# A two-layer mixer on one core: head in order of arrival, second group's bias row and exponential earlier, last mixing weights later, sums between x1 additions

## The chip, the cores and the metric

The kernel runs on 1 core of one Trainium2 chip. The metric is the device time of one execution in microseconds (us). A second number is the span, from the first to the last instruction of the core in the profiled execution.

## The reference, cut to what matters

The input `x` is (64, 32, 512): 64 batch elements, 32 channels, 512 columns. Two layers add to it one after the other:

```python
# layer 0: channels mixed per batch element, then a gated low-rank linear layer
h = gelu(cond @ W0 + b0); h = gelu(h @ W1 + b1)
att = softmax(h @ W2 + b2)                                  # (64, 8)
a = einsum('boi,bih->boh', einsum('bk,koi->boi', att, weight), x) + (att @ bias_k)[:, :, None]
x = x + a @ base_w.T + base_b + 2 * top-2-of-8 gated lora_B(lora_A(a))
# layer 1: a grouped convolution of 9 taps along the 512 columns, then a gated low-rank layer
c = conv(x, weight, groups=4, pad=4) + (cond @ c_weight.T)[:, :, None] + fside[None, :, None]
x = x + top-2-of-4 gated B(A(c))
```

All matrix products are wanted to fp32 accuracy.

## The kernel before, in words

**Tiling.** The 2048 rows (64 x 32) are four groups of 512 rows (`G` = 4); a group is four tiles of 128 rows (`TG` = 4); the 512 columns are four chunks of 128 (`DC` = 4). Everything is held transposed: a chunk is [128 columns, 512 rows].

**Products in parts.** A large product is made from rounded parts. ACT makes the high part of an operand (a copy into fp32r: `x_high`, `base_high`, `sums_high`, `x1_high`, `z_high`). POOL or DVE makes the low part, the operand minus its high part (`x_low`, `base_low`, `sums_low`, `x1_low`, `z_low`). TensorE (PE) then multiplies high by high, high by low and low by high (`hi_lo`, lines 1013 to 1015). So each operand passes ACT and then POOL or DVE before PE may use it.

**The engines.** Every engine has its own program, written out by hand in its order, and semaphores tie them: `wait_ge` holds the engine, and with it all that stands behind in its program. There is no scheduler.

**The head.** PE starts with filler matmuls (`keep_busy`, line 1006), the small net for `att`, the column sums of the first low-rank weights (`LGS`, line 1263), the first low-rank logits of group 0 (`x_logits`, line 1027), the base product of group 0 chunk by chunk (`x_base(0, t, (c,))`), the column sums of the base weights (`BSUM`, line 1292) and their turn into a column (`WSUM`, line 1300), then `x_first(1, ...)`, group 1's first product.

**A group's layer 0.** `x_first` and `x_base` give the products before mixing, `mix_logits` the gate logits, DVE the gates (`route0`), PE turns the gated part (`turn_lw`). `make_y(i)` mixes and adds the low-rank part chunk by chunk. DVE adds the bias row (`bias_x`, line 764) and makes `x1`, the layer's result (`make_x1`, line 770): chunk c of `x1` needs chunk c of `make_y`.

**A group's layer 1.** DVE makes sums of even and odd columns of `x1` (`sums`, line 831), ACT and DVE their parts. `project(p, t)` multiplies tile t of group p by three sets of shifted weights; ACT copies one product out (`s_out`, line 482), DVE adds it to the two others (`z_full`, lines 783 and 786), ACT makes the high part (`z_high`, 488 and 491), POOL the low part (`z_low`, 368 and 372). `taps(p)`, 27 matmuls, waits for the even half of `z_low(p, 3)` (semaphore `ze_lo` at 4(p+1)) before its first matmul. DVE then makes the gates (`route1`), PE turns (`turn_mw`) and multiplies (`experts1`).

**The loop.** For i = 1 and 2 PE's order is `make_y(i)`, `project(i-1, 0..3)`, `x_first(i+1, 0)`, `x_first(i+1, 1)`, `taps(i-1)`, the rest of `x_first(i+1)`, and so on. On POOL the same stage is `x_low(i+1, 0..3)` (line 363), then for each tile `z_low(i-1, t)` and `x1_low(i, t)` (line 379); for i = 1 `context(0)` (line 356) stands between. On ACT it is `x_high(i+1, 0..3)` (line 453), then for each tile `s_out`, `z_high`, `x1_high`. `x_high(2, 0)` stands behind `sums_high(0, 3)`, and so behind DVE's `sums(0, 3)`.

```python
                if n < G:
                    for c in range(DC):
                        x_low(n, c)
                    if i == 1:
                        pool.wait_ge(ctx_ok, 1)
                        pool.wait_ge(pjsum_ok, 1)
                        pool.wait_ge(mix_ok, BT * G)
                        context(0)
                    for t in range(TG):
                        z_low(p, t)
                        x1_low(i, t)
                    bias_rows(n)
```

Of the kernel before, what the change touches and what calls it, by code (L numbers as in the profile page):

```python
# [44 lines left out]
def two_layer_mixer(nc: bass.Bass, xT, early, wrep, lgw, wT, lbT, az, tapw, b1T, side, out):  # L45
    with ExitStack() as ctx:
# [60 lines left out]
        row_w = sb("row_w", [1, D])  # L107
# [38 lines left out]
        zl = sb("zl", [P, TG, TAPS, PJ], F32R)  # L146
        mwT = sb("mwT", [P, TOK], F32R)
# [4 lines left out]
        ud = x1_flat[:, 0, 2 * TOK:2 * TOK + 2 * NO].rearrange("p (h e) -> p h e", h=2)  # L152
# [43 lines left out]
        HID, ATT, LGS, BSUM, WSUM = 7, 6, 5, 1, 1  # L196
# [3 lines left out]
        ctx_b = ps[:, 6, NB:2 * NB]  # L200
# [9 lines left out]
        def lg_cols(t):  # L210
# [6 lines left out]
        in_base = [sem(f"in_base{c}") for c in range(DC)]  # L217
        xT_in = [[sem(f"xT_in{a}{c}") for c in range(DC)] for a in range(2)]
# [3 lines left out]
        attb_mm, attT_mm, attT_ok, prod_ok, agg_ok, mix_ok, mixb_mm, mixb_ok, obc_ok, obc_hi, obc_lo = (  # L222
            sem(n) for n in ("attb_mm", "attT_mm", "attT_ok", "prod_ok", "agg_ok", "mix_ok",
# [4 lines left out]
        lgsum_mm, lgsum_ok, bsum_mm, bsum_ok, wsum_mm, wsum_ok, brow_mm, xb_ok, ctx_mm, ctx_ok, pjsum_mm, pjsum_ok, pj_ctx_ok = (  # L228
            sem(n) for n in ("lgsum_mm", "lgsum_ok", "bsum_mm", "bsum_ok", "wsum_mm", "wsum_ok", "brow_mm", "xb_ok", "ctx_mm", "ctx_ok",
# [54 lines left out]
        def _(sp):  # L284
# [45 lines left out]
        def _(pool):  # L330
# [55 lines left out]

            pool.wait_ge(in_early, 16)
            pool.wait_ge(attT_ok, 1)
            bias_rows(0)
            pool.wait_ge(in_az, 16)  # L390
            nc.gpsimd.tensor_tensor(ue[:, :, :], az_s[:, 0, :, :], az_s[:, 1, :, :], ALU.subtract).then_inc(dif_ok, 1)
            pool.wait_ge(base_lo, DC)
            pool.wait_ge(base_hi, DC)
            nc.gpsimd.tensor_tensor(ud, az_s[:, 0, :, PJ:NE], az_s[:, 1, :, 0:NO], ALU.subtract).then_inc(dif_ok, 1)
            shifted_low(1, sw_l[:, :, :], az_s[:, 1, :, :], sw_h[:, :, :])
            pool.wait_ge(lb_lo, 1)
            for c in range(DC):
                x_low(1, c)
# [3 lines left out]
            shifted_low(3, vw_l[:, :, :], ud, vw_h[:, :, :])  # L402
            bias_rows(1)
# [40 lines left out]
        def _(act):  # L444
# [91 lines left out]
            def base_high(c):  # L536
# [7 lines left out]
                                 bias=early_s[:, A_B0:A_B0 + 1]).then_inc(h1_ok, 1)  # L544
            act.wait_ge(h2_mm, 1)
# [30 lines left out]
            act.wait_ge(dif_ok, 2)
            nc.scalar.activation(vw_h[:, :, :], ud, ACT.Copy).then_inc(suv_hi, 1)
            gate_exp(0, gate0, dif0_ok, ex0_ok)
            act.wait_ge(bsum_mm, 1)
            nc.scalar.activation(row_w[:, :], ps[0:1, BSUM, :], ACT.Copy).then_inc(bsum_ok, 1)  # L580
            for c in range(DC):
                x_high(1, c)
            for t in range(TG):
                p0_out(0, t)
            lwT_high(0)
            act.wait_ge(in_tap, 16)
# [3 lines left out]
            for g in range(1, G):  # L590
                mix_place(g)
            for t in range(TG):
                xa_out(1, t)
            bias_high(1)
            act.wait_ge(pjsum_mm, 1)
            nc.scalar.activation(pj_sum[:, :], psum_b, ACT.Copy).then_inc(pjsum_ok, 1)
            for t in range(TG):
                x1_high(0, t)
            gate_exp(1, gate0, dif0_ok, ex0_ok)
            p0_out(1, 0)  # L600
            p0_out(1, 1)
            p0_out(1, 2)
            lwT_high(1)
            p0_out(1, 3)
            for t in range(TG):
                sums_high(0, t)
            for i in range(1, G - 1):
# [3 lines left out]
                for t in range(TG):  # L611
                    s_out(p, t)
                    z_high(p, t)
                    x1_high(i, t)
                sums_high(i, 0)
# [65 lines left out]
        def _(dve):  # L681
# [47 lines left out]

            def logits(i, t):  # L730
# [26 lines left out]
            def bias_x(i, c):  # L757
# [96 lines left out]

            dve.wait_ge(att_mm, 1)
# [8 lines left out]
            for c in range(DC):  # L864
                x_low(c)
            base_low(0)
            dve.wait_ge(attb_mm, 1)
            dve.wait_ge(in_wrep, 16)
            mix_sum(1, prods[0], 0, TG)
            base_low(1)  # L870
            base_low(2)
            base_low(3)
            dve.wait_ge(mixb_mm, 1)
            dve.wait_ge(ctx_mm, 1)
# [4 lines left out]
            dve.wait_ge(in_side, 16)  # L879
            for j in range(BT):  # L880
                rows = slice(j * C, (j + 1) * C)
                last = nc.vector.tensor_scalar(ctxbias[rows, :], ctx_b[rows, j:NB:BT],
                                               side_s[rows, S_FS:S_FS + 1], None, ALU.add)
            last.then_inc(ctx_ok, 1)
            dve.wait_ge(lgw_hi, 1)
            minus(xw_l[:, :, 0:LG], lgw_s[:, :, :], xw_h[:, :, 0:LG]).then_inc(lgw_lo, 1)
# [555 lines left out]
```

## Time and profile before

| what | value |
|---|---|
| runs of the kernel before | 179.70 and 242.11 us, median 210.9 us |
| profiled execution | 180.72 us |
| its span | 179.0 us |
| PE busy | 173.0 us of the span |
| DVE, ACT, POOL busy | 127.3, 83.2, 84.2 us |

The median of two runs is the point midway between them. The profile is of one execution near the lower run. A row of the timeline gives start, duration, engine, line, operation, output and inputs, and in brackets the idle time before it and what ended it; rows of one kind that follow each other are merged. Starts are in us from the start of the span.

### The profile page before, as it was taken

To read this page: it belongs to the slowest core of one execution; us is meant where nothing else is said; L and a number is where in the kernel's file an instruction comes from. 1 tells how busy PE (TensorE), PEld (TensorE's weight loads), DVE (VectorE), ACT (ScalarE), POOL (GpSimd) and SP (SyncE) were. 2 spreads that over 40 slices of the span, in tenths; PEclk is the share of its full clock that TensorE was granted. 3 is DMA by queue.
4 is the path that set the end of the run, shared out by engine and by line. 5 is a ranking of instruction groups with operands and counts; after the bars stand their busy time and mean duration, and the time that the engine had idled before them with its cause. 6 is when DMAs were issued, how large, how long until landed. Compare 5 with 4: busy or idle time off the path is not lost.

```text
span 179.0 us, 3145 instructions
## 1 busy us (share of the span) xinstructions
PE 173.0 (97%) x1127; PEld 162.4 (91%) x1127; DVE 127.3 (71%) x271; ACT 83.2 (47%) x193; POOL 84.2 (47%) x86
## 2 busy tenths in 40 slices
PE   7999999999999999999999999999999999999990
PEld 7998888988997799999989999999899999999980
DVE  1159999988976943897998334987998863277661
ACT  3657747851634457624225176443224564136141
POOL 8024605993073979951007389830005787056000
PEclk9999999999999999999999999999999999999998
DMA  5999000004200330000023000000041000000336
GB/s 167 279 397 393 35 0 2 0 5 151 84 0 4 105 131 0 4 0 0 0 106 134 0 0 4 0 0 0 4 162 72 2 5 0 0 0 0 121 117 234
DMA packets 6639, 12.16 MB, mean 68 GB/s; under 512 B 736, under 2 KB 1632, under 8 KB 6624
## 3 DMA queue, kind: packets, MB, share of 16 engines
q1 hardware_dynamic: 6192, 11.57, 18.4%
q10 hardware_dynamic: 432, 0.39, 0.7%
q8 instruction: 9, 0.15, 0.4%
q14 instruction: 6, 0.05, 0.1%
HBM read 7.77 MB, written 4.19 MB: 67 GB/s over the span
## 4 chain that ended last, share of the span: by engine, by line
PE 93%; DVE 3%; ACT 1%; issue 1%; POOL 0%; ACTq 0%; DVEq 0%; POOLq 0%
PE ps L1013 22%; PE ps L1015 21%; PE ps L1014 21%; PE ps L1105 7%; PE ps L1006 3%; PE ps L1027 2%; PE ps L1044 2%; PE ps L1201 2%; PE ps L1202 2%; PE ps L1087 1%; PE ps L1263 1%; PE ps L1213 1%; PE ps L1292 1%; PE ps L1116 1%; DVE xsl L715 1%; DVE xT_s L764 1%
## 5 line engine op out<-in xcount | busy, mean ns | idle before, releaser
L1013 PE MATMUL ps<-xw_h,xTh 128*128 128x264 f32 (+1 forms) x96 | 30.4, 317 | 0.0
L1014 PE MATMUL ps<-xw_l,xTh 128*128 128x264 f32 (+1 forms) x96 | 29.9, 311 | 0.0
L1015 PE MATMUL ps<-xw_h,xTl 128*128 128x264 f32 (+1 forms) x96 | 29.8, 310 | 0.0
L363 POOL TENSOR_TENSOR xTl<-xT_s,xTh 128x512 fp32r<-128x512 f32 x12 | 15.2, 1298 | 24.1 <-ACT xTh L453 16.9
L368 POOL TENSOR_TENSOR zl<-outb,zh 128x340 fp32r<-128x340 f32 x15 | 14.4, 960 | 14.8 <-ACT zh L488 7.8
L783 DVE TENSOR_TENSOR outb<-ps,s_sb 128x340 f32<-128x340 f32 x16 | 8.2, 511 | 16.8 <-PE ps L1015 12.5
L379 POOL TENSOR_TENSOR x1Tl<-x1T,x1Th 128x512 fp32r<-128x512 f32 x12 | 16.0, 1348 | 8.5 <-DVE lw L743 8.5
L1105 PEld LDWEIGHTS ps<-mixT,xp 128*128 128x128 f32 x128 | 16.4, 191 | 2.3 <-DVE x1T L770 1.1
L1014 PEld LDWEIGHTS ps<-xw_l,xTh 128*128 128x128 f32 x96 | 18.1, 188 | 0.1
L1013 PEld LDWEIGHTS ps<-xw_h,xTh 128*128 128x128 f32 x96 | 18.1, 188 | 0.1
L1015 PEld LDWEIGHTS ps<-xw_h,xTl 128*128 128x128 f32 x96 | 18.1, 188 | 0.0
L1105 PE MATMUL ps<-mixT,xp 128*128 128x128 f32 x128 | 17.2, 277 | 0.3 <-DVE x1T L770 0.3
L488 ACT ACTIVATE zh<-outb 128x340 fp32r<-128x340 f32 x16 | 7.8, 489 | 17.1 <-DVE outb L783 12.4
L770 DVE SCALAR_TENSOR_TENSOR x1T<-ps,side_s,xT_s 128x512 f32<-128x512 f32 x16 | 12.0, 748 | 4.2 <-PE ps L1015 3.6
L379 POOL TENSOR_TENSOR xTl<-x1T,xTh 128x512 fp32r<-128x512 f32 x4 | 6.0, 1500 | 16.9 <-ACT xTh L511 16.9
L764 DVE SCALAR_TENSOR_TENSOR xT_s<-ps,sum_w,xT_s 128x512 f32<-128x512 f32 x16 | 11.7, 744 | 1.8 <-PE ps L1116 1.8
L476 ACT ACTIVATE xp<-ps 128x384 f32<-128x384 f32 x12 | 5.9, 490 | 14.3 <-PE ps L1015 14.2
L372 POOL TENSOR_TENSOR zl<-outb,zh 128x272 fp32r<-128x272 f32 x15 | 11.9, 796 | 0.0
L831 DVE TENSOR_TENSOR xs<-x1T 128x256 f32<-128x256 f32 x12 | 10.7, 909 | 0.6
L482 ACT ACTIVATE s_sb<-ps 128x340 f32<-128x340 f32 x16 | 7.1, 442 | 8.6 <-PE ps L1015 8.4
L496 ACT ACTIVATE ex<-dif 128x32 f32<-128x32 f32 (+1 forms) x8 | 1.8, 220 | 18.7 <-DVE dif L698 18.7
L351 POOL TENSOR_TENSOR xs<-attT,early_s 8x512 f32<-8x512 f32 x4 | 4.2, 1040 | 11.5 <-ACT attT L554 7.3
(229 smaller groups left out, 511.4 us busy)
## 6 DMA issues: line engine op xcount, KB each, us to landing
xT_s<-in_xT_dram SPq DMA_DIRECT2D x16, 256.0 KB, 4.2
out_dram<-outb SPq DMA_DIRECT2D x12, 256.0 KB, 2.2
x1T<-in_wT_dram SPq DMA_DIRECT2D x4, 256.0 KB, 6.2
x1T<-in_az_dram SPq DMA_DIRECT2D x1, 680.0 KB, 7.5
outb<-in_tapw_dram SPq DMA_DIRECT2D x1, 576.0 KB, 9.0
out_dram<-x1T SPq DMA_DIRECT2D x2, 256.0 KB, 2.5
lgw_s<-in_lgw_dram SPq DMA_DIRECT2D x1, 272.0 KB, 3.4
x1T<-in_lbT_dram SPq DMA_DIRECT2D x1, 256.0 KB, 7.6
```

The source lines that it names most:

```text
L363: nc.gpsimd.tensor_tensor(lo[:, c, :], xT_s[:, g % 2, c, :], hi[:, c, :].bitcast(F32), ALU.subtract).then_inc(x_lo, 1)
L368: nc.gpsimd.tensor_tensor(zl[:, t, 0:QE, :].rearrange("p k e -> p (k e)"), zf[:, t % 2, 0:NE], zh[:, t, 0:QE, :].bitcast(F32).rearrange("p ...
L372: nc.gpsimd.tensor_tensor(zl[:, t, QE:TAPS, :].rearrange("p k e -> p (k e)"), zf[:, t % 2, NE:NE + NO], zh[:, t, QE:TAPS, :].bitcast(F32). ...
L379: nc.gpsimd.tensor_tensor(lo, full, hi.bitcast(F32), ALU.subtract).then_inc(x1_lo, 1)
L764: nc.vector.scalar_tensor_tensor(out=xT_s[:, i % 2, c, :], in0=ps[:, BROW[i], :], scalar=sum_w[:, c:c + 1], in1=xT_s[:, i % 2, c, :], op0= ...
L770: nc.vector.scalar_tensor_tensor(out=x1T[:, i % 2, c, :], in0=ps[:, Y[c], :], scalar=side_s[:, S_BB + c:S_BB + c + 1], in1=xT_s[:, i % 2, ...
L783: nc.vector.tensor_tensor(zf[:, t % 2, 0:NE], ps[:, ring(t, "U"), 0:NE], s_sb[:, t % 2, :], ALU.add).then_inc(ze_ok, 1)
L831: nc.vector.tensor_tensor(full, even, odd, ALU.add).then_inc(xs_ok, 1)
L1013: nc.tensor.matmul(dst, sh, mh, start=start and c == 0, stop=False)
L1014: nc.tensor.matmul(dst, sh, ml, start=False, stop=False)
L1015: last = nc.tensor.matmul(dst, sl, mh, start=False, stop=stop and c == n - 1)
L1105: nc.tensor.matmul(ps[:, Y[c], cols(t)], p0[:, t, cols(c)], mixer(i, t), start=t == 0, stop=False)
```

## The change

1. **DMAs.** SP issues the first group's x and the base weights alternately, then group 1's x, then a second copy of the base weights laid out by output column (`wrow`, four DMAs of 256 KB, new input), then `az` and `side`. `tapw` and `b1T` wait until the sums of `wrow` are made, since they share its place.
2. **Column sums.** `BSUM` and `WSUM` leave PE: ACT copies `wrow` onto itself with an accumulator that gives `sum_w`. The sums of `lgw` and `az` are added up over chunks on POOL first, so that PE needs one fp32 matmul instead of four for each. The first moves behind `x_base(0, t, (1,))`.
3. **Head in order of arrival.** ACT makes `x_high(0, c)` and `base_high(c)` alternately, DVE their low parts; `x_logits` goes chunk by chunk; `x_base` of chunk 0 stands before the logits of chunks 1 to 3. Fillers are 2, 2, 2 and 3 instead of 4, 4 and 2.
4. **Moved to later or earlier.** `ctxbias` moves from DVE to ACT and to after `make_y(0)`; group 1's bias row to between `x_base(1, 1)` and `x_base(1, 2)`; group 1's exponential and the shifted weights on ACT and POOL move; the last group's mixing weights (`mix_late`) go from the head to between the `z_full` of i = 1.
5. **Sums between x1 additions.** On DVE `sums(0, 2)` and `sums(0, 3)` move behind `make_x1(1, 1)` and `make_x1(1, 2)`.
6. **POOL's loop.** For i = 1 and 2 `z_low(i-1, 0)` moves between `x_low(i+1, 1)` and `x_low(i+1, 2)`, and `context(0)` behind `z_low(0, 2)`.

The core of the diff:

```diff
@@ sync @@
             for c in range(DC):
                 load_xT(0, c)
-            sp.dma_start(side_s[:, :], side).then_inc(in_side, 16)
+                sp.dma_start(wT_s[:, c, :], wT[:, c, :]).then_inc(in_base[c], 16)
             for c in range(DC):
-                sp.dma_start(wT_s[:, c, :], wT[:, c, :]).then_inc(in_base[c], 16)
-            sp.dma_start(az_s, az).then_inc(in_az, 16)
+                load_xT(1, c)
             sp.dma_start(lbT_s, lbT).then_inc(in_lb, 16)
             for c in range(DC):
-                load_xT(1, c)
+                sp.dma_start(wrow_s[:, c, :], wrow[:, c, :]).then_inc(in_wrow[c], 16)
+            sp.dma_start(az_s, az).then_inc(in_az, 16)
+            sp.dma_start(side_s[:, :], side).then_inc(in_side, 16)
+            sp.wait_ge(wsum_ok, DC)
@@ gpsimd @@
                 if n < G:
-                    for c in range(DC):
-                        x_low(n, c)
-                    if i == 1:
-                        pool.wait_ge(ctx_ok, 1)
-                        pool.wait_ge(pjsum_ok, 1)
-                        pool.wait_ge(mix_ok, BT * G)
-                        context(0)
+                    x_low(n, 0)
+                    x_low(n, 1)
+                    z_low(p, 0)
+                    x_low(n, 2)
+                    x_low(n, 3)
                     for t in range(TG):
-                        z_low(p, t)
+                        if t:
+                            z_low(p, t)
+                        if i == 1 and t == 2:
+                            pool.wait_ge(ctx_ok, 1)
+                            pool.wait_ge(pjsum_ok, 1)
+                            pool.wait_ge(mix_ok, BT * (G - 1))
+                            context(0)
                         x1_low(i, t)
@@ scalar @@
+            for c in range(DC):
+                act.wait_ge(in_wrow[c], 16)
+                nc.scalar.activation(wrow_s[:, c, :], wrow_s[:, c, :], ACT.Copy,
+                                     accum_out=sum_w[:, c:c + 1]).then_inc(wsum_ok, 1)
@@ tensor @@
-            for c in range(DC):
-                last = nc.tensor.matmul(ps[:, LGS, 0:LG], ones[:, :], lgw_s[:, c, :], start=c == 0, stop=c == DC - 1)
-            last.then_inc(lgsum_mm, 1)
             keep_busy(4, 2)
-            x_logits(0, (0,))
+            x_logits(0)
...
+            pe.wait_ge(xl_ok, 2)
+            pe.wait_ge(lgt_ok, 1)
+            nc.tensor.matmul(ps[:, LGS, 0:LG], ones[:, :], lgw_t[:, 2, :], start=True, stop=True).then_inc(lgsum_mm, 1)
...
-            for n, part in enumerate((base_h, base_l)):
-                for c in range(DC):
-                    last = nc.tensor.matmul(ps[:, BSUM, :], ones_r[:, :], part[:, c, :],
-                                            start=n + c == 0, stop=n == 1 and c == DC - 1)
...
-            for c in range(DC):
-                last = nc.tensor.matmul(ps[:, WSUM, c:c + 1], row_w[0:1, cols(c)], ones[0:1, 0:1], start=True, stop=True)
```

**Three places in the instruction orders.** PE in the head, before (the small net's last matmul is 1260; 1263 are the column sums, 1027 the logits, 1268 and 1271 turn and place `att`):

```order
L1006 MATMUL ps<-ones_r 128x256 x4
L1260 MATMUL ps<-early_s,h2T 64x8
L1263 MATMUL ps<-lgw_s,ones 128x136 x4
L1006 MATMUL ps<-ones_r 128x256 x2
L1027 MATMUL ps<-lgw_s,xT_s 128x136 x4
L1268 MATMUL ps<-ident,att_n 8x64
L1271 MATMUL ps<-att_d,place_r 128x128
L1027 MATMUL ps<-lgw_s,xT_s 128x136 x12
```

The same place in the changed kernel, where fillers are line 1063, logits 1083 and the base product 1070 to 1072:

```order
L1063 MATMUL ps<-ones_r 128x256 x2
L1318 MATMUL ps<-early_s,h2T 64x8
L1063 MATMUL ps<-ones_r 128x256 x2
L1083 MATMUL ps<-lgw_s,xT_s 128x136 x4
L1322 MATMUL ps<-ident,att_n 8x64
L1325 MATMUL ps<-att_d,place_r 128x128
L1063 MATMUL ps<-ones_r 128x256 x3
L1070 MATMUL ps<-xw_h,x1Th 128x512
```

The four matmuls of the column sums are gone from between the net and the logits, and the base product follows the first four logits.

DVE from group 1's gates on, before (831 `sums`, 715 a low part, 764 `bias_x`, 770 `make_x1`):

```order
L831 TENSOR_TENSOR xs<-x1T 128x256 x2
L715 TENSOR_TENSOR lwTl<-ps,lwTh 128x512
L764 SCALAR_TENSOR_TENSOR xT_s<-ps,sum_w,xT_s 128x512
L715 TENSOR_TENSOR xsl<-xs,xsh 128x2x128
L831 TENSOR_TENSOR xs<-x1T 128x256
L715 TENSOR_TENSOR xsl<-xs,xsh 128x2x128
L831 TENSOR_TENSOR xs<-x1T 128x256
L770 SCALAR_TENSOR_TENSOR x1T<-ps,side_s,xT_s 128x512
```

The same stretch now (881 `sums`, 749 a low part, 810 `bias_x`, 816 `make_x1`), from the first `make_x1` of group 1:

```order
L816 SCALAR_TENSOR_TENSOR x1T<-ps,side_s,xT_s 128x512
L749 TENSOR_TENSOR xsl<-xs,xsh 128x2x128
L810 SCALAR_TENSOR_TENSOR xT_s<-ps,sum_w,xT_s 128x512
L816 SCALAR_TENSOR_TENSOR x1T<-ps,side_s,xT_s 128x512
L881 TENSOR_TENSOR xs<-x1T 128x256
L810 SCALAR_TENSOR_TENSOR xT_s<-ps,sum_w,xT_s 128x512
L816 SCALAR_TENSOR_TENSOR x1T<-ps,side_s,xT_s 128x512
L881 TENSOR_TENSOR xs<-x1T 128x256
L816 SCALAR_TENSOR_TENSOR x1T<-ps,side_s,xT_s 128x512
```

The last two `sums` stood before all four `make_x1` of group 1; now they stand behind the second and the third.

POOL at the start of i = 1, before (363 `x_low`, 356 `context`, 368 and 372 the two halves of `z_low`, 379 `x1_low`):

```order
L363 TENSOR_TENSOR xTl<-xT_s,xTh 128x512 x4
L356 TENSOR_TENSOR late<-pj_sum,ctxbias 128x272
L368 TENSOR_TENSOR zl<-outb,zh 128x340
L372 TENSOR_TENSOR zl<-outb,zh 128x272
L379 TENSOR_TENSOR x1Tl<-x1T,x1Th 128x4x128
```

And now (371 `x_low`, 376 and 380 `z_low`, 387 `x1_low`, 364 `context`):

```order
L371 TENSOR_TENSOR xTl<-xT_s,xTh 128x512 x2
L376 TENSOR_TENSOR zl<-outb,zh 128x340
L380 TENSOR_TENSOR zl<-outb,zh 128x272
L371 TENSOR_TENSOR xTl<-xT_s,xTh 128x512 x2
L387 TENSOR_TENSOR x1Tl<-x1T,x1Th 128x4x128
L376 TENSOR_TENSOR zl<-outb,zh 128x340
L380 TENSOR_TENSOR zl<-outb,zh 128x272
L387 TENSOR_TENSOR x1Tl<-x1T,x1Th 128x4x128
L376 TENSOR_TENSOR zl<-outb,zh 128x340
L380 TENSOR_TENSOR zl<-outb,zh 128x272
L364 TENSOR_TENSOR late<-pj_sum,ctxbias 128x272
L387 TENSOR_TENSOR x1Tl<-x1T,x1Th 128x4x128
```

Two `x_low` and the `context` moved from ahead of the first `z_low` to between the first and the last; for i = 2 the two `x_low` move likewise.

## Rows read from the trace of the kernel before

**Rows 1.** The page, part 1: busy time of each engine
```profile
PE 173.0 (97%) x1127; PEld 162.4 (91%) x1127; DVE 127.3 (71%) x271; ACT 83.2 (47%) x193; POOL 84.2 (47%) x86
```

**Rows 2.** Waits of PE: in all, times, longest
```profile
PE ps L1105 <- DVE x1T L770: 0.3, 1, 0.3
```

**Rows 3.** The chain that ended last, in order of time: start, duration, matmul passes
```profile
1.24 2.93 PE ps L1006 x12
...
7.65 2.11 PE ps L1263 x8
...
10.19 0.95 PE ps L1027 x8
...
21.79 1.85 PE ps L1292 x8
...
29.19 0.98 PE ps L1300 x8
...
44.73 0.89 PE ps L1313 x8
```

**Rows 4.** Timeline of PE, milestones of the groups
```profile
38.68 1.05 PE L1105 MATMUL ps<-mixT,xp 128*128 128x128 f32 x8
...
54.92 1.16 PE L1105 MATMUL ps<-mixT,xp 128*128 128x128 f32 x8
...
62.10 0.31 PE L1013 MATMUL ps<-sw_h,xsh 128*128 128x340 f32 x1
...
75.43 0.29 PE L1013 MATMUL ps<-zh,tap_h 128*128 128x272 f32 x1
...
94.19 1.05 PE L1105 MATMUL ps<-mixT,xp 128*128 128x128 f32 x8
...
100.53 0.32 PE L1013 MATMUL ps<-sw_h,xsh 128*128 128x340 f32 x1
...
113.86 0.29 PE L1013 MATMUL ps<-zh,tap_h 128*128 128x272 f32 x1
```

**Rows 5.** Timeline of DVE and ACT ahead of the third group's high parts
```profile
40.47 0.75 DVE L770 SCALAR_TENSOR_TENSOR x1T<-ps,side_s,xT_s 128x512 f32<-128x512 f32 x1
...
57.08 0.43 DVE L831 TENSOR_TENSOR xs<-x1T 128x256 f32<-128x256 f32 x1
...
57.54 0.42 ACT L516 ACTIVATE xsh<-xs 128x256 fp32r<-128x256 f32 x1 [0.45 <-DVE xs L831]
57.86 2.18 ACT L453 ACTIVATE xTh<-xT_s 128x512 fp32r<-128x512 f32 x4
63.24 0.46 ACT L482 ACTIVATE s_sb<-ps 128x340 f32<-128x340 f32 x1 [3.20 <-PE ps L1015]
```

**Rows 6.** Timeline of POOL in both loops
```profile
58.55 5.18 POOL L363 TENSOR_TENSOR xTl<-xT_s,xTh 128x512 fp32r<-128x512 f32 x4 [3.08 <-ACT xTh L453]
63.68 0.65 POOL L356 TENSOR_TENSOR late<-pj_sum,ctxbias 128x272 f32<-128x272 f32 x1
65.37 0.92 POOL L368 TENSOR_TENSOR zl<-outb,zh 128x340 fp32r<-128x340 f32 x1 [1.04 <-ACT zh L488]
...
73.93 1.12 POOL L368 TENSOR_TENSOR zl<-outb,zh 128x340 fp32r<-128x340 f32 x1
...
103.76 0.92 POOL L368 TENSOR_TENSOR zl<-outb,zh 128x340 fp32r<-128x340 f32 x1 [3.73 <-ACT zh L488]
...
112.34 1.10 POOL L368 TENSOR_TENSOR zl<-outb,zh 128x340 fp32r<-128x340 f32 x1
```

**Rows 7.** DVE's sums and POOL's `x1_low` by line: ns min/median/max
```profile
L831 DVE TENSOR_TENSOR xs<-x1T x12: 419/1142/1517, 50.0 to 116.5; 128x256 f32<-128x256 f32 x12
...
L379 POOL TENSOR_TENSOR x1Tl<-x1T,x1Th x12: 1279/1304/1469, 50.2 to 114.3; 128x512 fp32r<-128x512 f32 x12
```

**Rows 8.** Windows: length, busy of each engine (count), granted clock, DMA
```profile
75.43:78.83 3.40, 3.40 (x30) 3.40 (x29) 3.19 (x5) 1.58 (x5) 1.97 (x2) 1.00 0.00 0
...
174.00:179.00 5.00, 0.66 (x6) 0.45 (x4) 1.00 (x2) 0.99 (x3) 0.00 (x0) 0.84 0.61 210
```

More of the change, by code:

```diff
@@ L42, with two_layer_mixer @@
 S_CTX, S_FS, S_BB, S_N = 0, 128, 129, 133
-def two_layer_mixer(nc: bass.Bass, xT, early, wrep, lgw, wT, lbT, az, tapw, b1T, side, out):
+def two_layer_mixer(nc: bass.Bass, xT, early, wrep, lgw, wT, wrow, lbT, az, tapw, b1T, side, out):
     with ExitStack() as ctx:
@@ L195, in two_layer_mixer @@
         RING = (2, 3, 4, 5)
-        HID, ATT, LGS, BSUM, WSUM = 7, 6, 5, 1, 1
+        HID, ATT, LGS = 7, 6, 1
         BROW = (6, 7, 7, 7)
@@ L589, in _ @@
             nc.scalar.activation(b1_h[:, :], b1T_s, ACT.Copy).then_inc(b1_hi, 1)
[L590 to L596, printed above, removed]
+            mix_place(2)
             for t in range(TG):
@@ L599, in _ @@
             gate_exp(1, gate0, dif0_ok, ex0_ok)
+            act.wait_ge(pjsum_mm, 1)
+            nc.scalar.activation(pj_sum[:, :], psum_b, ACT.Copy).then_inc(pjsum_ok, 1)
+            act.wait_ge(in_side, 16)
+            for j in range(BT):
+                rows = slice(j * C, (j + 1) * C)
+                last = nc.scalar.activation(ctxbias[rows, :], ctx_b[rows, j:NB:BT], ACT.Identity,
+                                            bias=side_s[rows, S_FS:S_FS + 1])
+            last.then_inc(ctx_ok, 1)
             p0_out(1, 0)
             p0_out(1, 1)
+            sums_high(0, 0)
             p0_out(1, 2)
             lwT_high(1)
+            sums_high(0, 1)
             p0_out(1, 3)
-            for t in range(TG):
-                sums_high(0, t)
+            sums_high(0, 2)
+            sums_high(0, 3)
             for i in range(1, G - 1):
@@ L878, in _ @@
             last.then_inc(mixb_ok, 1)
[L879 to L886, printed above, removed]
+            x_low(3)
+            base_low(3)
             for t in range(TG):
@@ L911, in _ @@
             route0(1)
+            dve.wait_ge(suv_lo, 3)
             sums(0, 0)
             sums(0, 1)
+            bias_x(1, 0)
             lwT_low(1)
-            bias_x(1, 0)
+            bias_x(1, 1)
             sums_low(0, 0)
+            make_x1(1, 0)
+            sums_low(0, 1)
+            bias_x(1, 2)
+            make_x1(1, 1)
             sums(0, 2)
-            sums_low(0, 1)
+            bias_x(1, 3)
+            make_x1(1, 2)
             sums(0, 3)
-            make_x1(1, 0)
+            make_x1(1, 3)
             sums_low(0, 2)
             sums_low(0, 3)
-            for c in range(1, DC):
-                bias_x(1, c)
-                make_x1(1, c)
             for i in range(1, G - 1):
@@ L933, in _ @@
                     dve.wait_ge(b1_lo, 1)
-                for t in range(TG):
-                    z_full(p, t)
+                z_full(p, 0)
+                if i == 1:
+                    mix_late(0)
+                z_full(p, 1)
+                if i == 1:
+                    mix_late_sum(0)
+                z_full(p, 2)
+                if i == 1:
+                    mix_late(1)
+                z_full(p, 3)
+                if i == 1:
+                    mix_late_sum(1)
+                    dve.wait_ge(agg_ok, MIX_STEPS[G - 1])
                 sums(i, 0)
@@ L1019, in mixer, with x_logits @@
                 return mixT[:, TG * i + t, :, :].rearrange("p j o -> p (j o)")
[L1022 removed]
+            def x_logits(c):
                 pe.wait_ge(in_lgw, 16)
[L1024 to L1030 removed]
+                pe.wait_ge(xT_in[0][c], 16)
+                for t in range(TG):
+                    last = nc.tensor.matmul(ps[:, XLG[t // 2], lg_cols(t)], xT_s[:, 0, c, cols(t)], lgw_s[:, c, :],
+                                            start=c + t % 2 == 0, stop=c == DC - 1 and t % 2 == 1)
+                    if c == DC - 1 and t % 2:
+                        last.then_inc(xl_mm, 1)
             def mix_logits(i, t):
@@ L1320, in _ @@
             x_base(1, 3)
-            bias_row(1)
             for i in range(1, G - 1):
```

190 lines of the change are left out of this document (102 added, 88 removed).

## The prediction

> **What bounds the kernel now.** I read the page's first part, then PE's waits, then the chain in order of time, then the timelines of PE and of POOL. PE is busy 173.0 us of a span of 179.0 [rows 1]. Of its waits only one lies inside the work, 0.3 us in `make_y` of group 1 [rows 2]; the rest is the start and the writing out at the end. So the end is set by the sum of PE's matmuls, and each matmul taken away is a gain as long as PE's operands come as much earlier. The reader should therefore look at who stands just ahead of PE. In the first loop stage `taps(0)` starts at 75.43 [rows 4], and the half of `z_low` that it waits for ends at 73.93 + 1.12 = 75.05 [rows 6]: 0.38 us of slack. In the second stage it is 113.86 against 112.34 + 1.10 = 113.44: 0.42 us. POOL is busy for only 47% of the span [rows 1], but in these two stretches it works without a gap and is nearly as late as PE. A faster PE meets POOL there.
>
> **The sum against which execution.** The rows are of the execution of 180.72 us, span 179.0; 1.7 us lie around the span and I leave them. It is 30 us below the median of 210.9, which is the midpoint of 179.70 and 242.11. Nothing in the trace explains 242, so my numbers stand beside 179.70 and 180.72.
>
> **The head.** PE's work [rows 3]:
> - Column sums of `lgw`: eight passes in 2.11 become two. Passes of the same form take 0.95/8 = 0.12 in line 1027, so 0.24: a saving of 1.87.
> - The eight passes of 2.11 ran at 0.26 each, those 2.5 us later at 0.12: the clock came up between them, and that is seen from the pace alone. Eight passes of the logits now stand at that earlier place. I price them at the slow pace: 2.11 - 0.95 = 1.16 lost. The other end is 0, if the pace has already risen.
> - `BSUM` 1.85 and `WSUM` 0.98 go. The sums of `az` go from eight passes in 0.89 to two: 0.67 saved.
> - Ten fillers become nine: 2.93/12 = 0.24 saved.
>
> Sum: 1.87 - 1.16 + 1.85 + 0.98 + 0.67 + 0.24 = 4.45. What replaces them lies elsewhere. The four ACT copies with accumulator are not in this trace. The nearest row is a copy of the same size, 2.18 for four [rows 5]; with nothing for the accumulator that is the lower end, and twice that, 4.4, the upper. I take 3, near the row. They stand behind group 0's last copies out and feed only `bias_x(0, 0)`, which waits for the bias row behind `x_first(1)`; even 4.4 fits in that work. If that cover were gone, the excess over it would be lost. The four new DMAs bring 1 MB ahead of `az`; `az` is used on POOL only after `x_low(1)`, and `tapw` only before the first `z_full`. I cost all these at nothing. By order of arrival the first base product could start later than its operands, or sooner: I allow -1 to +1.5 us for the head.
>
> So `make_y(1)` starts at 54.92 - 4.45 = 50.47. Before, it took 62.10 - 54.92 = 7.18; in the next group, without DVE work in the way, 100.53 - 94.19 = 6.34 [rows 4]. The new order on DVE lets `make_x1(1, c)` follow its chunk, so I take 6.34, a further 0.84. `project(0, 0)` is at 56.81 and PE would reach `taps(0)` at 56.81 + (75.43 - 62.10) = 70.14, 5.29 earlier than before.
>
> **The first loop stage.** Moving the sums has a price. `x_high(2)` on ACT stands behind `sums_high(0, 3)`. That needs `sums(0, 3)`, which now stands behind `make_x1(1, 2)`. In `make_y(0)` the addition starts 40.47 - 38.68 = 1.79 after the start of its chunk [rows 4, 5]. Chunk 2 starts 2 x 6.34/4 = 3.17 after 50.47, so `make_x1(1, 2)` is at 55.43 and ends 0.75 later, 56.18. ACT takes up the sum 0.46 after its start and `x_high(2)` follows 0.32 later [rows 5]: 56.96, where it was 57.86. So ACT gains 0.9 where PE gains 5.3. The four `x_high` take 2.18, so `s_out(0, 0)` comes at 59.14 (its operand is ready near 58). From `s_out` to `z_low(0, 0)` it was 65.37 - 63.24 = 2.13 [rows 5, 6], of which a half us was a wait on PE; I keep 2.13: 61.27. From there to the half that frees `taps(0)` was 75.05 - 65.37 = 9.68 without a gap. Now two `x_low` at 5.18/4 = 1.29 and `context` at 0.65 stand in between: 9.68 + 2.59 + 0.65 = 12.92, so 74.19. PE waits 74.19 - 70.14 = 4.05 and `taps(0)` starts 1.24 us earlier than before instead of 5.29. The mixing weights put between the `z_full` (four DVE instructions) fit into DVE's waits there and cost nothing; PE would wait for them only if POOL were early.
>
> **The second loop stage.** Before, POOL had 3.73 us idle ahead of `z_low(1, 0)`, with all four `x_low(3)` done [rows 6]. Two of them now follow it: 113.44 + 2.59 = 116.03 against 113.86, a wait of 2.17. Beside DVE's sums POOL's `x1_low` goes from 1.28 to 1.47, and DVE's sums from 0.42 to 1.14 at the median [rows 7]. The chain now reaches further into these sums: three POOL instructions more at 0.1 to 0.2, I take 0.3 and allow 0 to 1.2. The loss is 2.47.
>
> By the Trainium skill's page SBUF — State Buffer, section Who interferes with whom, a DVE instruction with two SBUF inputs and a GpSimd one that reads SBUF exclude each other for the whole instruction, so that POOL would wait a whole DVE sum, 0.43, three times: the loss would be 3.5 and the time 182.9. The rows agree that both slow down, but POOL by 0.19 and not by 0.43.
>
> **The sum.** 180.72 - 4.45 - 0.84 + 4.05 + 2.47 = 181.95; I say 181.9. The gain of the head is real and is given back in two waits before `taps`. The third stage has POOL's old order and keeps its time.
>
> **Rivals.**
> - PE stays fed. The whole 5.29 is kept: 175.4. For it: POOL's 47%, and PE's almost unbroken work. Against it: slacks of 0.38 and 0.42 in rows, on an engine that works in order.
> - Only the first stage binds, the second finds room: 180.72 - 1.24 = 179.5. For it: the 3.73 idle us ahead of `z_low(1, 0)`. Against it: the `x_low` now stand behind it, where there is no idle time.
> - Slower: the clock falls in the wait before `taps(0)`. At the end of the trace PE works 0.66 us of the last 5.00 and the granted clock averages 0.84 there [rows 8], so it does fall to the lower of its two levels (1.2 for 2.4 GHz) when PE stands. In the stretch of `taps(0)`, 3.40 us, PE was at 1.00 [rows 8]; at half pace it would take 6.80: 181.95 + 3.40 = 185.3, or 183.6 if half of it is slow. It decides if the clock falls before POOL frees `taps(0)`, 4.05 us after PE has stopped. For it: 4 us of idle PE. Against it: no wait of that length occurs inside this trace, so nothing shows that the fall comes in time.
>
> The Trainium skill's page TensorE: Matmul & The Clock Gate, section HAM oscillation — how this bites in real kernels, says that a wait between bursts of matmuls can put the clock back so that each burst starts slow. By that rule the third rival is the forecast and the time is 183.6 to 185.3; the last five us of the trace agree with it, the inside of the trace has no case.
>
> **How the numbers follow.** Two per cent of 180.72 is 3.6 us, about what a measurement can tell here: below 177.1 is faster, above 184.3 slower. The forecast, two waits, has 0.50; with the head's -1 to +1.5 and contention up to +0.9 it runs from 180.5 to 184.0. PE fed: 0.12. One stage only: 0.16. Clock: 0.22, of which somewhat over half lies above 184.3. Faster is the first rival and a little of the second, 0.13; slower the larger part of the third and the forecast's edge, 0.16; the same 0.71. For eight in ten I leave out most of the first rival and the upper part of the third: 178.0 to 184.8.
>
> **What would show it.** PE's waits should have two new rows, both ended by POOL's `z_low` (line 376), near 4 and near 2.5 us; PE busy should fall by about 4.5, not the span. `make_y(1)` should start near 50.5 and `x_high(2)` near 57. If `make_y(1)` starts after 52, the head's sum is wrong. If PE's first wait is under 2 us, the chain over `sums(0, 3)` was priced too long. If the second is missing, the order on POOL didn't matter and the first rival's side is right. Matmuls of `taps(0)` at twice their pace would show the clock.

## The result, and the profile after

The changed kernel takes 186.86 us (median of 11 runs, 185.00 to 187.69), the kernel before 180.07 us (median of 10; its single run of 242.11 was not seen again). The ratio is 1.037 with a 95% interval of 1.032 to 1.041: slower, where 181.9 and "the same" had been forecast. The profiled execution is one of 187.62 us; before it was one of 180.72.

The page of the changed kernel, part 1, and the two rows of part 2 that show PE (40 slices of the span, tenths):

```profile
PE 172.9 (93%) x1098; PEld 162.4 (87%) x1098; DVE 127.3 (68%) x267; ACT 86.8 (47%) x204; POOL 89.2 (48%) x90
...
PE   7999999999999991899999999499999999999990
...
PEclk9999999999999999579999999789999999999997
```

Against [rows 1] PE has 29 instructions less and is busy for just as long. Its row has a slice at 1 and a slice at 4 in the middle of the work, and in the slices there and behind them the granted clock is down, to 5 and to 7. PE's waits (in all, times, longest) name who was late, where [rows 2] had one wait of 0.3:

```profile
PE ps L1070 <- POOL zl L376: 7.3, 2, 4.8
PE ps L1063 <- POOL ones_r L341: 1.2, 1, 1.2
```

The timeline of PE at the milestones of [rows 4], and the matmul that follows the first `taps`:

```profile
50.43 1.23 PE L1162 MATMUL ps<-mixT,xp 128*128 128x128 f32 x8
...
56.94 0.32 PE L1070 MATMUL ps<-sw_h,xsh 128*128 128x340 f32 x1
...
70.04 0.28 PE L1071 MATMUL ps<-xw_l,xTh 128*128 128x264 f32 x1
70.16 0.28 PE L1072 MATMUL ps<-xw_h,xTl 128*128 128x264 f32 x1
75.19 0.56 PE L1070 MATMUL ps<-zh,tap_h 128*128 128x272 f32 x1 [4.75 <-POOL zl L376]
...
81.42 0.28 PE L1070 MATMUL ps<-xw_h,xTh 128*128 128x264 f32 x1
...
119.20 0.56 PE L1070 MATMUL ps<-zh,tap_h 128*128 128x272 f32 x1 [2.58 <-POOL zl L376]
...
124.07 0.28 PE L1070 MATMUL ps<-xw_h,xTh 128*128 128x264 f32 x1
```

`make_y(1)` starts 4.49 earlier than in [rows 4], `project(0, 0)` 5.16 earlier, and `taps(0)` only 0.24 earlier: that is all that is left of the head's gain at that point. Then `taps(0)` takes 81.42 - 75.19 = 6.23 where it took 3.40, and `taps(1)` 124.07 - 119.20 = 4.87. Windows over the two waits and the two `taps` (length, busy of PE, PEld, DVE, ACT, POOL, granted clock, DMA):

```profile
70.44:75.19 4.75, 0.00 (x0) 0.03 (x1) 4.28 (x5) 3.16 (x10) 4.75 (x6) 0.93 0.00 0
75.19:81.42 6.23, 6.23 (x28) 6.23 (x28) 2.69 (x4) 0.42 (x1) 3.22 (x3) 0.50 0.01 3
116.46:119.20 2.74, 0.15 (x3) 0.03 (x1) 2.64 (x3) 0.94 (x3) 2.74 (x4) 0.95 0.00 0
119.20:124.07 4.87, 4.87 (x27) 4.87 (x28) 2.69 (x4) 0.42 (x1) 3.22 (x3) 0.68 0.02 3
```

During the first wait POOL is busy without a gap. The clock falls towards its end, and the whole of `taps(0)` runs at 0.50, which is 1.2 of 2.4 GHz; in [rows 8] the same stretch was at 1.00.

Where the 6.90 us between the two profiled executions lie (a start that PE was ready for is the start of the matmul ahead plus 0.12, the distance of the two starts at 70.04 and 70.16):

| stretch | before | after | difference |
|---|---|---|---|
| start to `project(0, 0)` | 62.10 | 56.94 | -5.16 |
| to where PE is ready for `taps(0)` | 13.33 | 13.34 | +0.01 |
| wait ahead of `taps(0)` | 0 | 4.91 | +4.91 |
| `taps(0)` | 3.40 | 6.23 | +2.83 |
| to where PE is ready for `taps(1)` | 35.03 | 35.03 | 0 |
| wait ahead of `taps(1)` | 0 | 2.75 | +2.75 |
| `taps(1)` | 3.40 | 4.87 | +1.47 |
| the rest | 63.46 | 63.55 | +0.09 |

Two waits that give back the whole gain and 2.5 more, and 4.30 of slow matmuls. The chain behind the first wait, on ACT, DVE and POOL, to be laid beside [rows 5, 6]:

```profile
56.81 0.42 ACT L537 ACTIVATE xsh<-xs 128x256 fp32r<-128x256 f32 x1 [1.23 <-DVE xs L881]
57.14 2.18 ACT L474 ACTIVATE xTh<-xT_s 128x512 fp32r<-128x512 f32 x4
59.23 0.43 ACT L503 ACTIVATE s_sb<-ps 128x340 f32<-128x340 f32 x1
```
```profile
60.63 0.73 DVE L768 TENSOR_TENSOR above<-att_last,wrep_s 128x512 f32<-128x512 f32 x1
...
65.33 0.68 DVE L768 TENSOR_TENSOR above<-att_last,wrep_s 128x512 f32<-128x512 f32 x1
```
```profile
60.97 1.18 POOL L376 TENSOR_TENSOR zl<-outb,zh 128x340 fp32r<-128x340 f32 x1 [0.15 <-ACT zh L509]
...
62.84 2.56 POOL L371 TENSOR_TENSOR xTl<-xT_s,xTh 128x512 fp32r<-128x512 f32 x2
65.34 1.82 POOL L387 TENSOR_TENSOR x1Tl<-x1T,x1Th 128x512 fp32r<-128x512 f32 x1
...
71.76 0.82 POOL L364 TENSOR_TENSOR late<-pj_sum,ctxbias 128x272 f32<-128x272 f32 x1
72.55 1.46 POOL L387 TENSOR_TENSOR x1Tl<-x1T,x1Th 128x512 fp32r<-128x512 f32 x1
73.97 1.08 POOL L376 TENSOR_TENSOR zl<-outb,zh 128x340 fp32r<-128x340 f32 x1
```

From `z_low(0, 0)` to the half that frees `taps(0)` it is 73.97 + 1.08 - 60.97 = 14.08, where [rows 6] gave 9.68. The two `x_low` and `context` in between are 2.56 + 0.82 of it; `z_low` takes 1.18 and an `x1_low` 1.82 just where DVE's first products of `mix_late` run.

### The profile page after: what moved, and what is told of

Same layout as the page of the kernel before. It is cut to its first block, busy times and chain, and to the rows that moved or that the text cites. A ratio compares the mean times of both kernels' runs of the same rounds, so it can differ in the third digit from the quotient of the medians.

```text
span 185.9 us, 3106 instructions
## 1 busy us (share of the span) xinstructions
PE 172.9 (93%) x1098; PEld 162.4 (87%) x1098; DVE 127.3 (68%) x267; ACT 86.8 (47%) x204; POOL 89.2 (48%) x90
## 4 chain that ended last, share of the span: by engine, by line
PE 77%; POOL 14%; ACT 3%; issue 2%; DVE 2%; ACTq 0%; DVEq 0%; POOLq 0%
PE ps L1070 18%; PE ps L1072 17%; PE ps L1071 17%; PE ps L1162 6%; POOL zl L376 4%; POOL x1Tl L387 4%; PE ps L1063 3%; POOL xTl L371 3%; PE ps L1083 3%; POOL zl L380 3%; PE ps L1100 2%; PE ps L1259 2%; PE ps L1260 1%; ACT xTh L474 1%; PE ps L1143 1%
## 5 line engine op out<-in xcount | busy, mean ns | idle before, releaser
L371 POOL TENSOR_TENSOR xTl<-xT_s,xTh 128x512 fp32r<-128x512 f32 x12 | 16.3, 1376 | 32.9 <-ACT xTh L474 28.4
L387 POOL TENSOR_TENSOR x1Tl<-x1T,x1Th 128x512 fp32r<-128x512 f32 x12 | 17.0, 1430 | 3.9 <-DVE lw L789 3.9
L1070 PE MATMUL ps<-zh,tap_h 128*128 128x272 f32 x27 | 10.0, 370 | 7.3 <-POOL zl L376 7.3
L1070 PEld LDWEIGHTS ps<-zh,tap_h 128*128 128x128 f32 x27 | 7.0, 259 | 7.7 <-issue 7.7
```

The lines of the kernel that those rows point to most:

```text
L371: nc.gpsimd.tensor_tensor(lo[:, c, :], xT_s[:, g % 2, c, :], hi[:, c, :].bitcast(F32), ALU.subtract).then_inc(x_lo, 1)
L387: nc.gpsimd.tensor_tensor(lo, full, hi.bitcast(F32), ALU.subtract).then_inc(x1_lo, 1)
L1070: nc.tensor.matmul(dst, sh, mh, start=start and c == 0, stop=False)
```

## The experiments

**The two orders, one at a time and together.** Theory A: the order on POOL and the order of the sums on DVE make the waits, and the waits lower the clock. Three runs take the changed kernel and restore one order or both. (Line numbers in the rows shift by a few with each edit; the names stay.)

Both orders as before:

```diff
@@ gpsimd @@
-                    x_low(n, 0)
-                    x_low(n, 1)
-                    z_low(p, 0)
...
+                    for c in range(DC):
+                        x_low(n, c)
+                    if i == 1:
...
+                        context(0)
@@ vector @@
+            sums(0, 2)
+            sums_low(0, 1)
+            sums(0, 3)
             make_x1(1, 0)
-            sums_low(0, 1)
             bias_x(1, 2)
             make_x1(1, 1)
-            sums(0, 2)
             bias_x(1, 3)
             make_x1(1, 2)
-            sums(0, 3)
             make_x1(1, 3)
```

> The changed kernel with DVE's sums(0, 2) and sums(0, 3) back ahead of group 1's make_x1, and POOL's four x_low and the context back ahead of z_low(i-1, 0); the head stays changed. Theory A (the two orders make the waits, the waits lower the clock): the head's 4.5 us stay, x_high(2) near 53.4, PE waits under 1 us ahead of taps(0) and not at all ahead of taps(1), no stretch of taps at 0.50 of the clock; time near 180.1 - 4.5 = 175.6 (175 to 177). Rival H (the new head or its later loads cost the loops something): a wait or slow matmuls remain and the time stays above 182.

Measured: 177.33 us, 0.984 of before (0.978 to 0.990). One wait of 1.34 us is left ahead of `taps(0)`, none ahead of `taps(1)`, and the clock holds behind it:

```profile
71.37:74.80 3.43, 3.43 (x27) 3.43 (x28) 3.13 (x5) 1.09 (x3) 2.19 (x2) 1.00 0.03 5
```

So 9.5 of the changed kernel's time come from these two orders, and the new head is a gain: the interval lies below 1, if not wholly below 0.98. The moves that make up the new head were made together in every run, so what each of them is worth was not tested. H falls; A's 175.6 was 1.7 too low, mostly by that wait.

POOL's order alone as before (the first hunk above):

> The changed kernel with only POOL's old order. Theory A: the wait ahead of taps(1), 2.74 us, and the 1.47 us that its taps took longer are gone, 4.2; in the first stage x_high(2) stays near 57.1, four x_low and the context are done near 64, and 9.7 us later taps(0) is free, near 73.7 instead of 75.05, so 1.3 less wait: 186.9 - 4.2 - 1.3 = 181.3 (180.5 to 182.5). Rival (the second wait comes from something other than the two x_low): over 184.

Measured: 182.30 us. The second wait is gone. The first is 4.32, only 0.43 less where A had 1.3 less: all four `x_low` and `context` now stand ahead of `z_low(0, 0)`, start late, and the four `x_low` take 5.95 for 5.18; the chain behind them takes 10.42 for 9.68:

```profile
57.08 5.95 POOL L371 TENSOR_TENSOR xTl<-xT_s,xTh 128x512 fp32r<-128x512 f32 x4 [5.20 <-ACT xTh L470]
63.00 0.63 POOL L364 TENSOR_TENSOR late<-pj_sum,ctxbias 128x272 f32<-128x272 f32 x1
63.60 0.91 POOL L376 TENSOR_TENSOR zl<-outb,zh 128x340 fp32r<-128x340 f32 x1
```

DVE's order alone as before (the second hunk):

> The changed kernel with only DVE's old order of the sums. Theory A: x_high(2) comes near 53.4, but z_low(0, 0) hangs on project(0, 0) and s_out(0, 0), near 59, so it starts near 60.8 as now, and the two x_low and the context behind it still cost what they cost: taps(0) free near 74.9, wait 3.5 to 4.5, second stage unchanged: 186 to 187. Rival D (ACT's late x_high(2) sets the first wait, as the prediction worked it out): taps(0) is free 3 to 4 us earlier and the clock falls less: 181 to 183.5.

Measured: 185.61 us, waits of 4.11 and 2.59. `x_high(2)` is 4.2 earlier (52.94), but POOL then idles 3.70 us for `z_low(0, 0)`, which hangs on `project(0, 0)` and `s_out`, and the chain behind it is as long as ever:

```profile
53.63 2.52 POOL L371 TENSOR_TENSOR xTl<-xT_s,xTh 128x512 fp32r<-128x512 f32 x2 [2.20 <-ACT xTh L474]
59.85 1.36 POOL L376 TENSOR_TENSOR zl<-outb,zh 128x340 fp32r<-128x340 f32 x1 [3.70 <-ACT zh L509]
```

So this run's rival D falls, which was the prediction's own reading of the first wait: with `x_high(2)` 4.2 earlier the wait shrinks by 0.64. From `project(0, 0)` to the end of the span this execution saves 1.9, and 1.4 of it are slow matmuls (`taps(0)` takes 4.85 for 6.23). Put together, by the medians: undoing the sums' order is worth 1.25 us with POOL's new order, less than executions of one kernel differ by (last section), and 5.0 with its old one. Two paths lead to `taps(0)`, and shortening one leaves the other.

**The same two orders on the kernel before.** POOL's order alone, with the old head:

```diff
-                    for c in range(DC):
-                        x_low(n, c)
...
+                    x_low(n, 0)
+                    x_low(n, 1)
+                    z_low(p, 0)
+                    x_low(n, 2)
+                    x_low(n, 3)
...
+                        if i == 1 and t == 2:
...
+                            context(0)
                         x1_low(i, t)
```

> The kernel before with only POOL's new order. Theory A (the two x_low and the context now stand in the chain of z_low in either stage): waits of about 2.9 and 2.4 us ahead of taps(0) and taps(1), and the clock falls in or after them for 1 to 2.8 us more each: 180.0 + 5.3 + 2 to 4.5 = 187.3 to 189.8. Rival R (the order binds only once the head is faster): no wait over 0.5 us, 180 to 181.

Measured: 190.06 us, 1.051 of before (1.046 to 1.056), waits of 3.4 and 2.6 us, and a time just above A's range. R falls: the order binds with the slow head too, and costs 9.5 us by itself.

The sums moved, with the old head and POOL's old order:

```diff
             bias_x(1, 0)
             sums_low(0, 0)
+            make_x1(1, 0)
+            sums_low(0, 1)
+            bias_x(1, 1)
+            make_x1(1, 1)
             sums(0, 2)
-            sums_low(0, 1)
+            bias_x(1, 2)
+            make_x1(1, 2)
             sums(0, 3)
-            make_x1(1, 0)
+            bias_x(1, 3)
+            make_x1(1, 3)
             sums_low(0, 2)
             sums_low(0, 3)
-            for c in range(1, DC):
-                bias_x(1, c)
-                make_x1(1, c)
```

> The kernel before with only DVE's sums(0, 2) and sums(0, 3), and the low parts behind them, moved between and behind the x1 additions. Theory A: make_y(1) takes 6.3 instead of 7.2, but x_high(2) comes near 61.4 instead of 57.9, x_low(2) and context are done near 67.9, taps(0) is free near 77.6 where PE stands ready at 74.6: a wait of 3.0 us and a slower clock after it, 180.0 - 0.8 + 3.0 + 1.5 to 2.8 = 183.7 to 185. Rival R (POOL's chain hangs on s_out alone): 179.2.

Measured: 186.33 us, 1.031 (1.026 to 1.036), one wait of 3.65, where A had 3.0; `taps(0)` takes 6.15 at a granted clock of 0.51, and the time is 1.3 above A's range. Either order alone makes the kernel before slower. The move of the sums was to shorten `make_y(1)`, and with the old head it does, from 7.18 to 6.44. With the new head it brings little: `make_y(1)` takes 6.51 in the changed kernel and 6.71 in the run with only DVE's old order.

**What the clock costs.** Fillers in front of the two waits:

```diff
             def taps(p):
                 pe.wait_ge(xb_ok, DC * (p + 2))
+                if p < G - 2:
+                    keep_busy(PJB, (36, 20)[p])
```

> The changed kernel with filler matmuls of 256 columns in front of the waits of taps(0) and taps(1), 36 and 20 of them, into the bank that taps writes next. Theory A (the clock falls because PE stands): the waits keep their ends, but taps runs at full pace: 6.23 and 4.87 us become 3.4 each, 186.9 - 2.83 - 1.47 = 182.6 (182 to 183.5). Rival W (taps is slow for another reason, such as its operands' memory being in use): taps stay at half pace and the time at 186.9 or a little over.

Measured: 184.03 us (182.68 to 185.19). POOL still frees `taps` as late as before, but PE works until then, and both `taps` take 3.40 at full clock:

```profile
76.80:80.20 3.40, 3.40 (x27) 3.40 (x28) 2.79 (x4) 0.42 (x1) 2.70 (x3) 1.00 0.00 0
...
118.04:121.44 3.40, 3.40 (x27) 3.40 (x28) 2.80 (x4) 0.42 (x1) 2.70 (x3) 1.00 0.00 0
```

From `project(0, 0)` to the end of the span it is 183.4 - 58.58 = 124.8, against 185.9 - 56.94 = 129.0: 4.2 less, as A said. The median fell by 2.8 only, and lies above A's range: two of the four runs lie near 182.8 and two near 185.2, and the profiled one, of 185.13, has a head that is 1.64 longer (last section). W falls: with the work of the other engines as before, `taps` is slow only where PE has stood.

**The rest of the first wait.** With both orders old, the first `z_full` stood behind two low parts on DVE, which took 2.28 beside POOL's `x_low`. They move up:

```diff
             make_x1(1, 1)
+            sums_low(0, 2)
             bias_x(1, 3)
             make_x1(1, 2)
+            sums_low(0, 3)
             make_x1(1, 3)
-            sums_low(0, 2)
-            sums_low(0, 3)
```

> The changed kernel with POOL's old order and DVE's sums early, as in the run with both orders old, and besides sums_low(0, 2) and sums_low(0, 3) moved from behind make_x1(1, 3) to behind make_x1(1, 1) and make_x1(1, 2). In the run with both orders old PE still waited 1.34 us ahead of taps(0): the first z_full stood behind these two low parts, 2.28 us long, till 59.6. Theory A (that queue sets the rest of the wait): the first z_full follows s_out near 58.1, z_low(0, 0) starts near 59.4 and the wait goes, 177.3 - 1.3 = 176.0 (175.3 to 176.8). Rival P (POOL's own x_low and context, till 59.4, set it): the wait shrinks by less than 0.5 us, over 176.8.

Measured: 177.50 us (175.94 to 178.35). The wait shrinks from 1.34 to 0.50, so P falls and A holds in the trace but for these 0.50. The median does not show it: the runs lie in two clusters.

The other way round, with the sums left between the additions and POOL's old order, ACT makes `x_high(2)` first:

```diff
             p0_out(1, 3)
+            for c in range(DC):
+                x_high(2, c)
             sums_high(0, 2)
             sums_high(0, 3)
...
-                for c in range(DC):
-                    x_high(n, c)
+                if i > 1:
+                    for c in range(DC):
+                        x_high(n, c)
```

> The changed kernel with POOL's old order (182.3), DVE's sums left between the x1 additions, and on ACT the four x_high(2) moved ahead of sums_high(0, 2) and sums_high(0, 3). Theory A (the first wait hangs on x_high(2) standing behind sums_high(0, 3)): x_high(2) starts near 50.5 instead of 56.4, x_low(2) and context are done before 57.5, z_low(0, 0) starts near 59.5, taps(0) is free near 69.5 and PE waits under 0.5 us with the clock at 1.00: 182.3 - 4.3 - 2.5 = 175.5 (175 to 177). Rival D (sums and their low parts on DVE set the wait): the wait stays over 2 us and the time over 179.

Measured: 177.52 us (175.87 to 178.34) against 182.30 without it; the wait is 0.61, the clock 1.00. The median lies above A's 177 for the same two clusters. So with POOL's old order nearly all of the harm that the new place of the sums does comes through ACT's program order, as the prediction said. This run's D falls.

**Two clusters, and the head.** The three runs of the last set compare on one chip. The first repeats the kernel with the low parts early.

> The same kernel as in the run with the low parts early, again, for comparison on one chip with the two that follow. Both theories: 176 to 178.4 in two clusters, as before. In the traces so far the head's matmuls reach full pace at about 5.5, 9.9 or 13.5 us, and make_y(1) starts at 49.7 where they do so early and at 52.1 where they do so last.

Measured: 176.14 us; five runs from 175.87 to 176.53 and one of 178.39. Denser fillers in the head:

```diff
-            keep_busy(4, 2)
+            keep_busy(4, 4)
```

(in all three places of two fillers)

> The same with four filler matmuls instead of two in each of the first three places, as the kernel before had in two of them. Theory F (the shorter fillers let the full pace come late in a part of the runs): pace doubles by 10 us in all runs, no run in the upper cluster, median 176.0 to 176.8 although six fillers more cost up to 1.4 us at the slow pace where nothing hides them. Rival N (the upper cluster has nothing to do with fillers): two clusters as before, median 177.3 to 178.6.

Measured: 175.93 us, 0.977 of before (0.973 to 0.982); four runs from 175.69 to 175.93 and two at 177.25 and 177.66. The upper cluster is still there, against F, some 1.5 above the lower one instead of 2.4, and the median is lower than N had: neither theory came out whole. Whether the fillers narrow the spread is not shown by two runs, and with six runs each the medians are not told apart.

The last run keeps these fillers and gives PE other work in the rest of the wait:

> The same as the run with denser fillers, and x_first(2, 2) of PE moved ahead of taps(0), so that PE has 1.45 us of other work where it still waited 0.50 us. Theory A: no wait ahead of taps(0), 0.5 us under the run with denser fillers. Rival G (taps(0) 1.45 us later makes DVE's gates late for turn_mw(0)): a new wait of up to 1 us at turn_mw, the same time or slower.

```diff
+                if i == 1:
+                    x_first(n, 2)
                 taps(p)
-                x_first(n, 2)
+                if i > 1:
+                    x_first(n, 2)
                 x_first(n, 3)
```

Measured: 176.34 us (175.62 to 177.18). No wait ahead of `taps(0)` any more, and a new one of 0.29 at `turn_mw`:

```profile
PE ps L1231 <- DVE late L849: 0.3, 1, 0.3
```

Both A and G are seen. From `project(0, 0)` to the end of the span it is 173.9 - 56.45 = 117.45 against 175.5 - 57.77 = 117.73 with the denser fillers alone, 0.28 less of A's 0.5; the medians do not show it. The three kernels of this set lie 2.2 to 2.3% under the kernel before, with intervals from 0.973 to 0.984: below both kernels, by about 2%.

## Why the prediction was wrong, point by point

- **The head** was right in kind, and its agreement to 0.04 is luck. `make_y(1)` is at 50.43 for 50.47, `project(0, 0)` at 56.94 for 56.81. But of eight traces with this head five start `make_y(1)` between 49.67 and 49.88, with the logits at full pace, and two at 52.07 and 52.21, past the 52 that was to show the sum wrong. The price of 1.16 for logits at the slow pace fits this execution and not those five. The ACT copies with accumulator, priced at 3 between 2.2 and 4.4, took 2.5 together, from 27.20 to 29.66, and stayed hidden.
- **x_high(2)** was right: 57.14 for 56.96, and for the reason given, as the run with `x_high(2)` first shows. That it sets the first wait holds with POOL's old order only; with the new one a second path, over `project(0, 0)` and `s_out`, ends nearly as late.
- **The first wait** was forecast at 4.05 and is 4.91 by starts. The term mis-sized is the chain on POOL, 12.92 forecast, 14.08 measured, from a start 0.30 earlier than forecast (60.97 for 61.27). The mixing weights were to "fit into DVE's waits there and cost nothing": on DVE they do, but where they run, POOL's `z_low` and `x1_low` take 1.18 and 1.82, which is 0.26 and 0.5 over the 0.92 and 1.30 of [rows 6, 7]. The kernel before with POOL's new order has no mixing weights at that place, and there the same two take 0.93 and 1.29 and the chain 77.96 + 1.08 - 65.56 = 13.48:

```profile
65.56 0.93 POOL L368 TENSOR_TENSOR zl<-outb,zh 128x340 fp32r<-128x340 f32 x1 [4.16 <-ACT zh L492]
...
69.67 1.29 POOL L379 TENSOR_TENSOR x1Tl<-x1T,x1Th 128x512 fp32r<-128x512 f32 x1
...
77.96 1.08 POOL L368 TENSOR_TENSOR zl<-outb,zh 128x340 fp32r<-128x340 f32 x1
```

  So 0.60 of the missing 1.16 goes with the mixing weights, though no run moves them alone. The other 0.56 is there without them: the longer chain reaches further into DVE's sums (beside them `context` takes 0.82 for 0.65, `x1_low` 1.44 for 1.30, `z_low` 1.12 and 0.95 for 0.92 and 0.78), and that was priced, at 0.3, for the second stage only.
- **The second wait** was forecast at 2.47 and is 2.75. The chain is 12.70 (117.97 + 1.08 - 106.35) for 9.68 + 2.59 + 0.30 = 12.57. The Trainium skill's page SBUF — State Buffer, section Who interferes with whom, says that a DVE instruction with two SBUF inputs and a GpSimd (POOL) one that reads SBUF contend for a port that one of them holds alone. As the prediction read it, with POOL held for three whole sums, the chain would take 13.56. POOL was held for far less; the sums on DVE were the ones that grew, from 0.42 alone to 1.3 beside POOL here.
- **The step that failed most is the pace of `taps`.** The sum carried both at 3.40; they took 6.23 and 4.87. The third rival had the mechanism, the place and the price, 185.3 if all of `taps(0)` is slow, with a chance of 0.22; `taps(0)` lost 2.83 of the 3.40. The reason against it was that nothing inside the trace showed that the fall comes in time. That weighed missing evidence as evidence, and a row did exist: the end of the trace of [rows 8], cut into single microseconds.

```profile
174.00:175.00 1.00, 0.66 (x6) 0.45 (x4) 1.00 (x2) 0.58 (x2) 0.00 (x0) 1.00 0.19 63
...
176.00:177.00 1.00, 0.00 (x0) 0.00 (x0) 0.00 (x0) 0.00 (x0) 0.00 (x0) 1.00 1.03 368
177.00:178.00 1.00, 0.00 (x0) 0.00 (x0) 0.00 (x0) 0.00 (x0) 0.00 (x0) 0.69 0.77 253
178.00:179.00 1.00, 0.00 (x0) 0.00 (x0) 0.00 (x0) 0.00 (x0) 0.00 (x0) 0.50 0.00 0
```

  PE stops at 174.66, and the clock falls in the microsecond from 177: a mean of 0.69 between 1.00 and 0.50 puts the fall near 177.4, 2.7 us after PE stopped, where the wait was forecast at 4.05. The Trainium skill's page TensorE: Matmul & The Clock Gate, section HAM oscillation — how this bites in real kernels, says that a wait between bursts of matmuls can make the next burst start slow. The runs here agree: after 4.75 and 2.58 us both `taps` start at 0.50. And the rival looked at one wait: the second, of 2.75, lowered the clock as well, for 1.47 more.
- In numbers: 187.62 - 181.95 = 5.67 is 4.30 of clock, 0.86 and 0.28 of waits, 0.13 of a head a little later, and 0.10 of the rest.
- **PE busy** was to fall by 4.5. It stayed at 173 for 29 matmuls less: the 4.30 of slow matmuls took the place of the 4.45 that went. With the dip in the clock's row, this is how the page alone shows the slow stretch.

## What to carry to other kernels

Before work is taken from the engine that sets the end, look at the slack of who feeds it, 0.4 us here, and at whether its own start comes earlier too. With both old orders PE was ready for `taps(0)` 5.6 us earlier than before and POOL had freed it 3.8 earlier; with the new ones POOL freed it at 75.05, as before, and PE's whole gain was lost. An idle stretch of PE of a few us is best priced twice, as the wait and as the slow matmuls behind it, until a trace shows the clock holding; filler matmuls show the second part by themselves. The end of a trace, where PE stands, is a first place to look, if it is cut finely enough. And an order on an engine that is 48% busy can set the end: test moves on such engines one at a time and together, since two paths to the same wait hide each other.

## What had not been expected

The clock fell late, and twice only after PE was back at work. In the run with DVE's old order the second wait of 2.59 leaves the clock at 1.00, `taps(1)` starts at full pace, and 1.4 us later the pace halves in the middle of it:

```profile
116.83:118.20 1.37, 1.36 (x11) 1.37 (x12) 1.27 (x3) 0.29 (x1) 1.37 (x2) 1.00 0.06 12
118.20:121.53 3.33, 3.33 (x17) 3.33 (x16) 1.44 (x2) 0.13 (x1) 1.86 (x2) 0.51 0.00 0
```

In the kernel before with POOL's new order the same comes 1.3 us after the end of its second wait, of 2.59 as well. Waits of 0.50, 0.61 and 1.34 brought no fall in these traces; all those of 2.58 us and more did.

In the head, the moment at which matmuls reach full pace differs between executions of the same head, though the granted clock reads 1.00 throughout. The eight logits passes, and the first base product in the last two traces (the changed kernel, both orders old, and `x_high(2)` first):

```profile
7.52 2.02 PE L1083 MATMUL ps<-lgw_s,xT_s 128*128 128x136 f32 x8
```
```profile
6.88 1.17 PE L1079 MATMUL ps<-lgw_s,xT_s 128*128 128x136 f32 x8
...
10.09 0.39 PE L1067 MATMUL ps<-xw_l,x1Th 128*128 128x512 f32 x1
```
```profile
11.42 0.63 PE L1070 MATMUL ps<-xw_l,x1Th 128*128 128x512 f32 x1
```

Full pace came near 10, 5.5 and 13.5 us, and `make_y(1)` started at 50.43, 49.86 and 52.21. In three traces with the old head and its longer fillers it came between 9.5 and 10.4. That is the spread of 2.4 us between runs of one version, and the prediction's saving of 0.24 for a filler less did not see it. Why it comes so differently stays open.
